# Attention with a routed feed-forward: q and k for the scores as three bf16 parts instead of two fp32r parts

**Trace summary.** How to read it: one execution, slowest core, us unless ns; L and a number is a source line. 1 busy time by engine, 2 the same in 40 slices (tenths; PEclk the granted TensorE clock), 3 DMA queues, 4 the chain that set the end, 5 groups by cost and what they waited for, 6 DMA issues and landing times.

```text
span 1088.0 us, 29393 instructions
## 1 busy us (share of the span) xinstructions
PE 962.3 (88%) x9185; PEld 640.7 (59%) x9185; DVE 779.6 (72%) x2006; ACT 688.5 (63%) x1402; POOL 636.9 (59%) x953
## 2 busy tenths in 40 slices
PE   3789999999999999999999999879899889998840
PEld 1344455555545545545555555449899879988740
DVE  3667778888888888888788888945444464467745
ACT  1266676777777777777777776736756645556553
POOL 7022434754855756756657648637667456557774
PEclk9899999999999999999999999969999999999985
DMA  7523133243243243332432433433223223275515
GB/s 167 192 80 112 54 109 114 59 144 108 63 141 104 80 128 102 95 118 76 126 117 61 144 108 90 132 107 87 84 62 87 69 74 84 68 224 169 171 47 174
DMA packets 132775, 117.73 MB, mean 108 GB/s; under 512 B 54426, under 2 KB 97985, under 8 KB 132448
## 3 DMA queue, kind: packets, MB, share of 16 engines
q1 hardware_dynamic: 120016, 96.36, 30.7%
q0 software_dynamic: 8704, 17.06, 4.6%
q10 hardware_dynamic: 3904, 2.43, 0.9%
HBM read 65.26 MB, written 53.81 MB: 109 GB/s over the span
## 4 chain that ended last, share of the span: by engine, by line
PE 63%; DVE 8%; DMA 7%; issue 7%; ACT 5%; POOL 4%; SPq 4%; ACTq 1%; DVEq 0%; POOLq 0%
PE ring L1167 10%; PE ps_v L1091 10%; PE ring L1151 10%; PE ring L1028 9%; PE ring L1059 7%; PE ring L1074 4%; SPq L347 3%; DMA qk_d<-qarea 3%; DVE negmax L1211 3%; PE ps_m L934 3%; PE ps_m L905 3%; DMA qarea<-qk_d 2%; ACT probs L734 2%; PE ps_m L916 2%; DVE mhl L1228 2%
## 5 line engine op out<-in xcount | busy, mean ns | idle before, releaser
L1211 DVE TENSOR_REDUCE negmax<-ring 128x2 f32<-128x1024 f32 (+3 forms) x512 | 409.5, 817 | 87.7 <-PE ring L1074 82.2
L734 ACT ACTIVATE probs<-ring 128x768 f32<-128x768 f32 (+1 forms) x384 | 337.4, 882 | 165.2 <-PE ring L1028 162.6
L604 POOL TENSOR_SCALAR_AFFINE_SELECT probs<-probs 128x512 f32<-128x512 f32 x256 | 163.3, 641 | 269.5 <-ACT probs L734 267.2
L854 ACT ACTIVATE vpad<-ring,b_s 128x128 f32<-128x128 f32 x576 | 164.2, 369 | 107.3 <-PE ring L1151 106.9
L639 POOL DMA_INDIRECT y_d<-vpad,xs x144 | 146.0, 1014 | 112.7 <-DVE vpad L1495 84.9
L1028 PE MATMUL ring<-qarea,kside 64*128 64x512 f32 (+3 forms) x1024 | 177.7, 385 | 14.7 <-DVE negmax L1211 7.3
L1059 PE MATMUL ring<-kside,qarea 64*128 64x256 f32 (+2 forms) x1024 | 165.9, 361 | 27.3 <-DMA qarea<-qk_d 16.7
L1028 PEld LDWEIGHTS ring<-qarea,kside 64*128 64x128 f32 x1024 | 86.7, 186 | 166.5 <-issue 119.9
L1091 PE MATMUL ps_v<-probs,vpad 128*32 128x512 f32 (+3 forms) x2048 | 179.6, 447 | 4.5 <-POOL probs L604 4.5
L1167 PE MATMUL ring<-qarea,vpad 128*128 x1152 | 159.8, 282 | 19.1 <-ACT vpad L854 18.3
L1151 PE MATMUL ring<-vpad,w_t 128*128 128x128 f32 x1152 | 158.1, 281 | 9.8 <-issue 9.6
(11 more groups left out here) (176 smaller groups left out, 1076.2 us busy)
## 6 DMA issues: line engine op xcount, KB each, us to landing
qk_d<-qarea SPq DMA_DIRECT2D x62, 256.0 KB, 2.6
kside<-qk_d SPq DMA_DIRECT2D x96, 128.0 KB, 3.0
qarea<-qk_d SPq DMA_DIRECT2D x90, 128.0 KB
xs<-rows_d SPq DMA_DIRECT2D x144, 66.0 KB, 1.9
probs<-y_d SPq DMA_DIRECT2D x16, 512.0 KB, 4.4
xin<-L_attn_x SPq DMA_DIRECT2D x16, 256.0 KB, 3.0
att_d<-attt SPq DMA_DIRECT2D x16, 256.0 KB, 3.0
rows<-att_d SPq DMA_DIRECT2D x16, 256.0 KB
```

The lines of the kernel that those rows point to most:

```text
L604: pool.affine_select(out=diag, in_=diag, pattern=[[0, 4], [1, P]], compare_op=ALU.is_ge, fill=0.0, base=0, channel_multiplier=-1).then_inc ...
L734: nc.scalar.activation(of_unit(h // 2, part), ring[:, 2 * part % 3, :, (0, P, P)[part]:S], ACT.Exp, scale=SCALE).then_inc(sem("exp_done"), 1)
L854: ins = nc.scalar.activation(ht[:, n % 4, c, :], ps_a[:, n % 4, c * P:(c + 1) * P], ACT.Gelu_apprx_tanh, bias=b1_s[:, bass.ds(e, 1), c:c + ...
L1211: ins = nc.vector.tensor_reduce(negmax[:, n // 6 % 2, qb, s:s + 2], ring[:, (2 * n + 1) % 3, :, c0:c0 + nk], AX.X, ALU.max, negate=True)
```

**Timings so far.**

| what | value |
|---|---|
| time, median of 3 | 1087.08 us (1086.73 to 1089.58) |
| profiled execution | 1090.71 us, span 1088.0 us |
| TensorE busy / weight loads | 962.3 us (88%) / 640.7 us (59%) |
| VectorE busy | 779.6 us (72%), of which maxima (line 1211) 409.5 us |
| ScalarE busy | 688.5 us (63%) |
| GpSimd busy | 636.9 us (59%) |
| share of TensorE in the chain that ended last | 63% |
| GpSimd tensor_tensor 128x512 f32 (line 677); copy (line 682) | 1280 ns; 612 ns |
| store of a q or k part to DRAM (256 KB); back into k rows (128 KB) | 2.6 us; 3.0 us to landing |

**Computes.**

```python
Q = to_heads(x @ Wq); K = to_heads(x @ Wk); V = to_heads(x @ Wv)   # x: 16 batches x 512 x 128; 16 heads of 8
scores = einsum('bhqd,bhkd->bhqk', Q, K) / sqrt(8)                 # causal mask, softmax, @ V, @ Wo + bo
x = layernorm(x + attention)
# layernorm with gamma, beta; top-2 of 8 experts (128 -> 512 -> gelu -> 128), weighted sum of the two
x = layernorm(x + (x + experts))
```

**Modification.** q and k are split in three bf16 parts. Six of eight rows hold six kinds of products of one head (1-1, 1-2, 2-1, 1-3, 3-1, 2-2), so each half of the array has one head per product and k has an array for every pair of heads. The third part is made by GpSimd (`low_parts`). There are three stores per side in place of two, each of half the size, and as many placing DMAs, whose rows of 2 KB become 1 KB. k is projected at head step 0 and q at step 2 (before: 2 and 3), the transposition of x goes to step 11 of the batch before. The maxima are transposed as two bf16 parts by a product with a bf16 identity; placing them takes two DMAs. The expert weights w1 get memory of their own.

```diff
-    qk_d = nc.dram_tensor("qk_d", (2, 2, 2, P, S), F32, kind="Internal").ap()
+    qk_d = nc.dram_tensor("qk_d", (2, 2, 3, P, S), BF16, kind="Internal").ap()
...
-        kside = sb("kside", [P, 2, 2, NH // GH, S], F32R)
-
-        qarea = sb("qarea", [P, 12, S], F32R)
-        qside = [qarea[:, 4:8], qarea[:, 0:4]]
-        qhl, khl = qarea[:, 8:10], qarea[:, 10:12]
+        kside = sb("kside", [P, 2, NH // 2, S], BF16)
+
+        qarea = sb("qarea", [P, 18, S], BF16)
+        qodd = sb("qodd", [P, NH // 2, S], BF16)
+        qside = [qarea[:, 0:8], qodd]
+        qparts, kparts = qarea[:, 8:11], qarea[:, 11:14]
+        left = qarea[:, 14:18].rearrange("p r n -> p (r n)").bitcast(F32).rearrange("p (w n) -> p w n", w=2)
...
-        mhl = sb("mhl", [P, QB, 2, 2, 2], F32R)
-        mt = sb("mt", [2 * GH, S])
+        mhl = sb("mhl", [P, QB, 2, 2, 4], BF16)
+        mt = sb("mt", [4 * GH, S], BF16)
...
-        w1_s = kside[:, 0].bitcast(F32).rearrange("p a g n -> p (a g n)").rearrange("p (e f) -> p e f", e=E)
-        w2_s = qarea[:, 4:12].bitcast(F32).rearrange("p r n -> p (r n)").rearrange("p (e c d) -> p e c d", e=E, c=FC)
+        w1_s = sb("w1_s", [P, E, F])
+        w2_s = qarea[:, 0:16].rearrange("p r n -> p (r n)").bitcast(F32).rearrange("p (e c d) -> p e c d", e=E, c=FC)
...
-        MISC = {0: ("xT", 1, 0), 1: ("mT", 0, 1), 2: ("kT", 1, 0), 3: ("qT", 1, 0), 4: ("v", 1, 0),
+        MISC = {0: ("kT", 1, 0), 1: ("mT", 0, 1), 2: ("qT", 1, 0), 4: ("v", 1, 0),
                 5: ("mT", 0, 2), 6: ("uT", -1, 1), 8: ("aT", -1, 0), 9: ("mT", 0, 3), 10: ("nT", -2, 0),
-                12: ("wo", -1, 0), 13: ("mT", 1, 0), 14: ("uT", 0, 0)}
...
+        KINDS = ((0, 0, 1, 0, 2, 1), (0, 1, 0, 2, 0, 1))
...
-            act.dma_start(qside[b.parity][SPARE:P:MSTEP, g, :].bitcast(F32), mt[:, :]).then_inc(
-                sem("max_placed"), 16)
+            for e in range(2):
+                act.dma_start(qside[b.parity][SPARE:P:MSTEP, 2 * g + e, :], mt[8 * e:8 * e + 8, :]).then_inc(
+                    sem("max_placed"), 16)
...
-        def store_side(sp, b, side, what, hl):
+        def store_side(sp, b, what, part):
             name = "qk"[what]
-            if hl == 0:
+            if part == 0:
                 need(sp, sem(name + "_high"), 1, b, 1, sem("sp_passed"))
                 need(sp, sem(name + "_placed"), PLACED[what], b, -PLACED[what], sem("sp_passed"))
             else:
-                need(sp, freed(name + "T"), 1, b, 1, sem("sp_passed"))
-            sp.dma_start(qk_d[b.parity, what, hl], side[:, hl, :].bitcast(F32)).then_inc(
-                sem(f"{name}_stored{hl}"), 16)
-
-        def place_side(sp, b, what, hl):
+                need(sp, sem(name + "_parts"), 2, b, part, sem("sp_passed"))
+            sp.dma_start(qk_d[b.parity, what, part], (qparts, kparts)[what][:, part]).then_inc(
+                sem(f"{name}_stored{part}"), 16)
+
+        def place_side(sp, b, what, part):
             name = "qk"[what]
-            need(sp, sem(f"{name}_stored{hl}"), 16, b, 16, sem("sp_passed"))
-            for part in range(3):
-                if ((0, 0, 1), (0, 1, 0))[what][part] != hl:
-                    continue
-                of = qk_d[b.parity, what, hl].rearrange("(g e y) n -> e y g n", e=2, y=2 * HD)
-                for e in range(2):
-                    row = 2 * part + e
-                    to = kside[row:P:RSTEP, b.parity, e] if what else qside[b.parity][row:P:RSTEP]
-                    sp.dma_start(to.bitcast(F32), of[e]).then_inc(sem(name + "_placed"), 16)
+            need(sp, sem(f"{name}_stored{part}"), 16, b, 16, sem("sp_passed"))
+            of = qk_d[b.parity, what, part].rearrange("(m y) n -> y m n", y=2 * HD)
+            for kind in range(6):
+                if KINDS[what][kind] == part:
+                    to = kside[kind:P:RSTEP, b.parity] if what else qside[b.parity][kind:P:RSTEP]
+                    sp.dma_start(to, of).then_inc(sem(name + "_placed"), 16)
...
-                    sp.dma_start(qside[nxt.parity][SPARE:P:MSTEP, :, :].bitcast(F32),
-                                 kside[SPARE + 1:P:MSTEP, nxt.parity, 0].bitcast(F32)).then_inc(sem("q_cleared"), 16)
-                store_side(sp, nxt, khl, 1, 0)
-                store_side(sp, nxt, khl, 1, 1)
+                    sp.dma_start(qside[nxt.parity][SPARE:P:MSTEP], kside[SPARE + 1:P:MSTEP, nxt.parity]).then_inc(
+                        sem("q_cleared"), 16)
+                store_side(sp, nxt, 1, 0)
                 place_side(sp, nxt, 1, 0)
+                store_side(sp, nxt, 1, 1)
+                store_side(sp, nxt, 1, 2)
                 if not first:
-                    store_side(sp, nxt, qhl, 0, 0)
-                    store_side(sp, nxt, qhl, 0, 1)
+                    store_side(sp, nxt, 0, 0)
                 place_side(sp, nxt, 1, 1)
+                place_side(sp, nxt, 1, 2)
                 if not first:
                     place_side(sp, nxt, 0, 0)
+                    store_side(sp, nxt, 0, 1)
+                    store_side(sp, nxt, 0, 2)
                     place_side(sp, nxt, 0, 1)
+                    place_side(sp, nxt, 0, 2)
...
+            def low_parts(b, what):
+
+                name = "qk"[what]
+                parts = (qparts, kparts)[what]
+                need(pool, freed(name + "T"), 1, b, 1)
+                need(pool, sem(name + "_stored1"), 16, b, 0)
+                pool.tensor_copy(parts[:, 1], left[:, what]).then_inc(sem(name + "_parts"), 1)
+                need(pool, sem(name + "_parts"), 2, b, 1)
+                need(pool, sem(name + "_stored2"), 16, b, 0)
+                pool.tensor_tensor(parts[:, 2], left[:, what], parts[:, 1], ALU.subtract).then_inc(
+                    sem(name + "_parts"), 1)
+
+            for what in (1, 0):
+                low_parts(At(0, 0, False), what)
...
+                    if nxt.exists(NB) and nxt.value > 0 and h in (1, 3):
+                        low_parts(nxt, int(h == 1))
...
-                need(act, sem("max_placed"), 64, b, 16 * g)
-                nc.scalar.activation(mt[:], ps_m[0:2 * GH, :], ACT.Copy).then_inc(freed("mT"), 1)
+                need(act, sem("max_placed"), 128, b, 32 * g)
+                nc.scalar.activation(mt[:], ps_m[0:4 * GH, :], ACT.Copy).then_inc(freed("mT"), 1)
+
+            def copy_x(act, b):
...
+                if h == 0 and nxt.value == 0:
+                    copy_x(act, nxt)
+                if h == 11 and i.plus(2).exists(NB):
+                    copy_x(act, i.plus(2))
+                if nxt.exists(NB) and h in (0, 2):
+                    what = int(h == 0)
+                    name = "qk"[what]
+                    need(act, ready(name + "T"), 1, nxt, 1)
+                    need(act, sem(name + "_stored0"), 16, nxt, 0)
+
+                    need(act, sem(name + "_parts"), 2, nxt, 0)
+                    nc.scalar.activation((qparts, kparts)[what][:, 0], ps_m[:], ACT.Copy).then_inc(
+                        sem(name + "_high"), 1)
+                    if h == 2 and i.value == -1:
+                        place_first_q(act, nxt)
...
-                    ins = pe.transpose(ps_m[0:2 * GH, q * P:(q + 1) * P],
-                                       mhl[:, q].bitcast(F32).rearrange("p a b c -> p (a b c)"), ident[:])
+                    ins = pe.matmul(ps_m[0:4 * GH, q * P:(q + 1) * P],
+                                    mhl[:, q].rearrange("p a b c -> p (a b c)"), identb[:], start=True, stop=True)
...
-                                        kside[rows, i.parity, e, g, kb * P:(kb + 1) * P],
-                                        qside[i.parity][rows, g, q0:S], start=True, stop=True)
+                                        kside[rows, i.parity, m, kb * P:(kb + 1) * P],
+                                        qside[i.parity][rows, m, q0:S], start=True, stop=True)
...
-                                  qside[b.parity][rows, g, qb * P:(qb + 1) * P],
-                                  kside[rows, b.parity, e, g, 0:nk], start=(c0 == 0), stop=False)
+                                  qside[b.parity][rows, m, qb * P:(qb + 1) * P],
+                                  kside[rows, b.parity, m, 0:nk], start=(c0 == 0), stop=False)
...
-            def low_part(b, side, name, high, stage):
-                need(dve, sem(high), 1, b, 1)
-                nc.vector.tensor_tensor(side[:, 1], ps_m[:], side[:, 0].bitcast(F32),
-                                        ALU.subtract).then_inc(freed(stage), 1)
+                                            mhl_of(0), ALU.subtract).then_inc(sem("max_split"), 1)
+
+            def second_part(b, what):
+
+                name = "qk"[what]
+                need(dve, sem(name + "_high"), 1, b, 1)
+                nc.vector.tensor_tensor(left[:, what], ps_m[:], (qparts, kparts)[what][:, 0],
+                                        ALU.subtract).then_inc(freed(name + "T"), 1)
...
-                            if at == 7:
```

(69 more changed lines are left out.)

**Estimate beforehand.** TensorE was taken to set the pace over the 16 batches, with VectorE's 35.2 us the other limit. A batch going from 41.7 to about 38.7 us saves 48 us over 16; forecast 1039 us, 1010 to 1068.

**Outcome.** Change in run time: +2.0%.

The changed kernel takes 1111.24 us (median of 10 runs, 1106.31 to 1117.87) against 1088.65 us for the kernel before (10 runs of its own); the ratio is 1.0201, with a 95% interval of 1.0165 to 1.0236. It is slower by 2.0%; 1039 us, faster, had been forecast.

A forecast was written before the change was run, and what follows sets the result against it.

The forecast's parts named there:

- q's way: Two GpSimd passes before the third store, 2.09 us of store, then placing; one head step earlier; 1 us a batch waiting allowed.
- the sum: Per batch: TensorE loses 3.6 to 5 us, 1 us of waiting allowed; 41.7 to about 38.7 us, 3 us times 16.
- The strongest way to the other side: Placed q and k parts land late, TensorE waits 4 us or more at step 8 every batch; about 1100 us; slower 0.09.
- A chance of 0.09: The chance the prediction gave to the changed kernel being slower; faster had 0.87 and same 0.04.
- TensorE's saving: In each batch, TensorE loses 3.6 to 5 us and falls to 35 to 37 us.
- the scores: Score products on TensorE: cheaper bf16 weight loads save 2.4 us a batch, up to 4 if loads hide altogether.
- the transpositions of maxima: Four on TensorE take 0.53 us a group; at 0.21 us, four groups give back 1.2 us a batch.
- the products for the maxima: On TensorE: number and width stay, streaming no faster by bf16, already near one column per cycle; no saving.
- A batch of 38.7 us: Forecast batch time, from 41.7 us, with TensorE at 35 to 37 us and VectorE's 35.2 us the other limit.

**Why the prediction was wrong.**

- **Main cause of the slowdown: the q and k parts of the next batch came too late, because SyncE's queue held them up.** The parts go to DRAM ("stores") and back into row order ("placings") through that queue. The change projects k two head steps earlier and shortens TensorE's steps, so the parts were both ready earlier and wanted earlier. But SyncE issued its DMAs in their order, and ahead of the first store stood a load of x that waits for a sum of GpSimd. The first part of k lay ready for 4.0 us (440.51 to 444.51 us); then a longer row of stores and placings (17.8 against 15.4 us) ran on, and TensorE stood idle some 4 us at head step 8, where the next batch's maxima begin. Moving only that load behind the placings takes the kernel from 1111 to 1073.4 us, 1.3% below the kernel before (1089), and the wait for placed parts from 15.7 to 1.2 us in 240 us. The same move in the kernel before gains nothing (1089.9 us, ratio 1.0024). Letting the stores go ahead of placings in the queue, with the load left in place, also helps: 1084.0 us.

- **The step that failed.** The prediction said that q's way "starts one head step earlier" and allowed 1 us a batch of waiting for the placed parts. It dated the start of the way by when the product is made, and did not look at what stands ahead of the store in the queue that issues it. The trace of before held the answer: the load of x went out as soon as GpSimd's sum was done at 467.25 us, the queue was free at 468.39 us, and the first part of k was ready at 469.96 us. That left 1.6 us of room for a projection that the change moved forward by two steps. Nor did the way have slack at its end: TensorE already waited for placed parts in three of six batches, 3.4 us in all. Measured, the wait is 2.6 us a batch (15.7 us over six).

- **A second cost that the sum did not have.** After the idle 4 us the granted clock is 0.50 (1.2 GHz) for 4 us and 0.69 for the next 2 us. Over six whole batches the mean clock fell from 1.00 to 0.95, and with the load moved it is 0.99; TensorE's busy time for a batch is 38.0 us in the changed kernel and 36.8 us with the load moved, for the same products. So about 1.2 us a batch go with the lower clock, on top of the wait.

- **The strongest way to the other side named the right place and, by luck, nearly the right time, with the wrong reason.** It said that parts land late at step 8 and the time becomes about 1100 us, for GpSimd's passes and rows of half the size. Without GpSimd's passes the kernel took 1109.7 us, no change. Placings into k rows, 128 KB with rows of 1 KB, landed after 2.7 us, those with 2 KB after 3.0 us. What was late was the issue, and behind that the one more store landing that the queue waits for. A chance of 0.09 was too low for a way with so little room.

- **What was right: TensorE's saving.** Weight loads of the scores fell from 184 to 95 ns, and with the load moved TensorE is busy 36.8 us a batch in place of 40.9 us, 4.1 us less, where 3.6 to 5 us had been forecast. The parts of that sum came out otherwise. By added durations the scores gave 2.5 us (2.4 to 4 forecast) and the transpositions of maxima 0.8 us (1.2 forecast), while the products for the maxima, counted at nothing, gave 1.3 us.

- **What was mis-sized even so: the time between TensorE's products.** A batch of 38.7 us with TensorE at 35 to 37 left 1.7 to 3.7 us for all its gaps; with the load of x moved they measure 4.7 us. A batch was to become 3 us shorter, and becomes 0.8 us shorter (42.3 to 41.5 us). Two kernels without the late placing, one with the load moved (1073.4 us) and one that places only the first parts (1069.8 us), end at nearly the same time, 34 and 31 us above the forecast. Over six batches with the load moved TensorE waits 10.4 us for VectorE's maxima, 8.6 us for its subtraction that leaves the second part, a wait that the kernel before did not have, and 6.4 us for ScalarE's exponentials. With VectorE's maxima over half of their columns the first two are gone, and the kernel falls to 1050.0 us and 39.6 us a batch. So VectorE, busy 35.0 us of 41.5 and joined to TensorE by three ring slots, holds back about 2 us a batch. Of the 11 us that remain, the first two batches are about half, by estimate: the sum took 3 us for each of 16, but the third batch's first mask comes at 130.94 us there and at 130.79 us in the kernel before. The other half stays open.

**What to carry to other kernels.**

When a change makes data ready earlier or wants it earlier, read the issuing queue from the top: a DMA that waited for another engine held back the transfers behind it here, a ready store by 4.0 us, and in the profile the blame shows on the transfers. Order a queue by the time at which its waits come true, and issue the stores that others wait for before long rows of placings. A gap on TensorE costs more than its length when the granted clock is low after it (0.50 for 4 us here). And a time per batch is best read from whole batches: the cut stretch made the loss 3.5 us a batch, whole batches 2.0 us.

**What was not expected of the hardware.**

VectorE's cast of the maxima (128x16, f32 to bf16) takes 186 ns as the median of 22 in the stretch, and up to 1,940 ns. In the kernel with the load of x moved, the timeline shows one of the long ones:

```profile
472.61 0.65 POOL L629 TENSOR_SCALAR_AFFINE_SELECT probs<-probs 128x512 f32<-128x512 f32 x1
472.72 1.81 DVE L1257 CAST mhl<-negmax 128x16 bf16<-128x16 f32 x1
473.21 1.27 POOL L697 TENSOR_TENSOR xc<-xc,gam_b 128x512 f32<-128x512 f32 x1
...
475.71 0.34 PE L1059 MATMUL ring<-qarea,kside 64*128 64x256 bf16 x4 [1.53 <-DVE negmax L1240]
```

The cast starts while GpSimd works and ends at 474.53 us, 0.05 us after GpSimd's product ended; TensorE then waits 1.53 us for the maximum behind it. In the same trace 15 of the casts take over 1 us, and each of them ends 0.04 to 0.06 us after such a product of GpSimd (128x512). The Trainium skill (SBUF — State Buffer, section "SBUF: two separate sides") says that VectorE and GpSimd share a port pair which one instruction holds to its end while the other is blocked, where VectorE's instruction runs in a mode that takes two ports or has two inputs in SBUF. This trace agrees with it, 1.81 us against 0.19; no run here took these products of GpSimd away to show it as the cause, and none shows which ports the cast took. Not all of GpSimd's work does it: at 124.72 us a cast took 0.19 us wholly within a small product of GpSimd (128x8, 123.98 to 125.65 us). The kernel before has such casts too (median 182 ns, longest 1,860 ns), so they do not explain the difference between the two.
